# Rotary products with features on partitions, and their halves stacked by DMA

**Trace summary.** The page is one execution under the profiler, slowest core; times in us unless marked ns, Lnnn a source line. Parts: engine busy times, 40 slices in busy tenths (PEclk is TensorE's granted clock), DMA queues, the critical chain, the costliest instruction groups (busy, mean ns, idle before and its releaser), DMA issues.

```text
span 2345.4 us, 36186 instructions
## 1 busy us (share of the span) xinstructions
PE 2199.8 (94%) x12834; PEld 1869.2 (80%) x12834; DVE 1610.3 (69%) x5019; ACT 916.6 (39%) x2286; POOL 871.5 (37%) x1174
## 2 busy tenths in 40 slices
PE   5879999999999999999999999999999999999987
PEld 1258888788878888788888888788887888788876
DVE  4348776677776776677866777777766778667763
ACT  2225443344533444244434445334442444334441
POOL 2124333344334332443433442444424434444422
PEclk8889999999999999999999999999999999999997
DMA  8961222332232221322233222332222222332222
GB/s 325 373 207 42 77 77 104 120 115 77 78 135 97 79 82 68 122 100 77 84 122 133 77 77 95 118 104 77 77 99 105 94 90 86 143 91 85 84 65 106
DMA packets 80131, 256.23 MB, mean 109 GB/s; under 512 B 10097, under 2 KB 10257, under 8 KB 77905
## 3 DMA queue, kind: packets, MB, share of 16 engines
q1 hardware_dynamic: 76368, 242.00, 29.6%
q0 software_dynamic: 3584, 11.91, 1.4%
HBM read 222.81 MB, written 31.08 MB: 108 GB/s over the span
## 4 chain that ended last, share of the span: by engine, by line
PE 59%; DVE 23%; ACT 10%; issue 3%; DMA 3%; POOL 1%; SPq 0%; POOLq 0%; DVEq 0%
PE mb L483 12%; PE mb L485 12%; PE mb L484 11%; DVE pT L1228 4%; PE sk L483 4%; DVE sk L1211 4%; PE sk L485 4%; PE sk L484 4%; ACT pr L909 3%; PE mb L582 3%; PE mb L555 2%; DVE nb L1214 2%; DMA acc<-in_wmod 2%; PE sk L570 2%; PE sk L571 2%
## 5 line engine op out<-in xcount | busy, mean ns | idle before, releaser
L1688 POOL TENSOR_TENSOR pr<-pr,rsm 128x128 f32<-128x128 f32 (+3 forms) x512 | 369.6, 723 | 1021.5 <-DVE rsm L1222 1019.8
L909 ACT ACTIVATE pr<-sk,nb 128x128 f32<-128x128 f32 (+3 forms) x512 | 270.3, 528 | 466.2 <-DVE nb L1214 465.9
L916 ACT ACTIVATE pT<-mb 128x128 fp32r<-128x128 f32 (+3 forms) x512 | 212.6, 435 | 150.9 <-PE mb L582 141.5
L1211 DVE CUSTOM_DVE_ANT_0 sk<-sk,cst 128x128 f32<-128x128 f32 (+3 forms) x512 | 250.4, 489 | 8.4 <-PE sk L571 6.9
L1228 DVE TENSOR_TENSOR pT<-mb,pT 128x128 fp32r<-128x128 f32 (+3 forms) x512 | 237.4, 483 | 26.5 <-ACT pT L916 23.2
L1681 POOL TENSOR_TENSOR rr<-rr 128x256 f32<-128x256 f32 x256 | 191.4, 748 | 137.4 <-DVE rr L1180 134.3
L582 PE MATMUL mb<-cst,pr 128*128 128x128 f32 x1280 | 213.3, 276 | 14.3 <-DVE q L1143 9.5
L876 ACT ACTIVATE qa<-mb,qbg 128x512 fp32r<-128x512 f32 x128 | 87.7, 685 | 344.9 <-PE mb L485 189.1
L483 PE MATMUL mb<-wvo,cxT 128*128 128x512 f32 x512 | 211.6, 413 | 6.5 <-DVE acc L1242 3.2
L485 PE MATMUL mb<-wvo,cxT 128*128 128x512 f32 x512 | 202.2, 395 | 0.0
L484 PE MATMUL mb<-wvo,cxT 128*128 128x512 f32 x512 | 202.2, 395 | 0.0
(11 more groups left out here) (211 smaller groups left out, 5784.1 us busy)
## 6 DMA issues: line engine op xcount, KB each, us to landing
wvo<-wvo_d SPq DMA_DIRECT2D x33, 2048.0 KB, 7.9
wp<-wp_d SPq DMA_DIRECT2D x130, 384.0 KB, 3.2
wr<-wr_d SPq DMA_DIRECT2D x33, 780.0 KB, 4.3
xn<-in_x SPq DMA_DIRECT2D x16, 1024.0 KB, 9.2
pT<-base_d SPq DMA_DIRECT2D x8, 2048.0 KB, 7.5
rr<-in_heads_w SPq DMA_DIRECT2D x16, 576.5 KB, 8.1
cxT<-ff_d SPq DMA_DIRECT2D x8, 1056.0 KB, 10.3
wvo_d<-cxT SPq DMA_DIRECT2D x16, 512.0 KB, 8.4
```

The costliest lines, as they stand in the source:

```text
L909: nc.scalar.activation(pr[:, j % 2, o:o + w], sk[i][:, 0:w], ACT.Exp, bias=nb[:, j % 2, i:i + 1], scale=-1.0, accum_out=sm[:, j % 2, i:i + ...
L916: nc.scalar.activation(pTv[:, HI, 0:i + 1, i * P:(i + 1) * P], mb[pl.slot("m")][:, 0:w].rearrange("p (k n) -> p k n", n=P), ACT.Copy).then ...
L1211: nc.vector.tensor_tensor_reduce(ps, ps, maskt[:, S - w:S], -SCALE, 3.0e38, ALU.add, ALU.min, nmx[:, j % 2, i:i + 1]).then_inc(s_min, 1)
L1688: nc.gpsimd.tensor_tensor(pr[:, j % 2, o:o + w], pr[:, j % 2, o:o + w], rsm[:, j % 2, i:i + 1].broadcast_to([P, w]), ALU.mult).then_inc(p_ ...
```

**Old kernel.**

| what | before |
|---|---|
| median of three runs | 2348.47 us |
| the profiled execution's own time / its span | 2347.21 / 2345.4 us |
| PE (TensorE) busy | 2199.8 us (94%) x12834 |
| DVE (VectorE) busy | 1610.3 us (69%) x5019 |
| ACT (ScalarE) busy | 916.6 us (39%) x2286 |
| POOL (GpSimd) busy | 871.5 us (37%) x1174 |
| the chain that ended last | PE 59%, DVE 23%, ACT 10%, issue 3%, DMA 3%, POOL 1% |
| granted TensorE clock | 0.979 of full speed |
| DMA queue of SyncE | 242.00 MB, 29.6% of 16 engines |

**Task.**

```python
kv_c = x @ W_kvd + b_kvd                                  # 128 wide
keys_r = _apply_rope(heads(kv_c @ W_kr + b_kr, 64))
q_c = x @ W_qd + b_qd                                     # 384 wide
queries_r = _apply_rope(heads(q_c @ W_qr + b_qr, 64))
# _apply_rope: t1, t2 = halves of 32
#   concat([t1*cos - t2*sin, t2*cos + t1*sin])
scores = (queries_c @ keys_c^T + queries_r @ keys_r^T) / sqrt(192)
probs = softmax(where(causal, -1e9, scores))
```

**Change tried.** The weights of the rotary products are laid out on the host with the first halves of a group's four heads (128 columns) ahead of the second halves. `spin` makes one such half for all 512 tokens, features on partitions: nine matmuls of 512 columns for queries, three for keys, two halves each. VectorE adds the bias and multiplies by cosine and by sine in one instruction each; GpSimd subtracts and adds; ScalarE rounds the sum to the high part, GpSimd computes the rest. SyncE then stacks the halves of each head by four DMA transfers (`pack`) into the operands of the scores. The softmax shift of all 16 heads is one product and four small transposes for each batch (`shift`, `shiftT`), and the matmuls for bias rows go. The correction of the row maximum (`nb`) takes the shift as two scalars in place of a scalar and a tensor. The orders on the engines are rewritten to match; a few are changed further on ScalarE and VectorE. The program's DMA scratch is set to 2048.

```diff
-            def rotate(g, t, k, new=False):
-                tok = slice(t * P, (t + 1) * P)
...
+            def spin(n, kind, half, new=False):
+                ps = m_bank()
+                cols = slice(half * HF, (half + 1) * HF)
+                if kind == QQ:
...
                     for m in range(NM):
-                        three(ps[:, 0:QW], [qcT[:, hl, m, tok] ...], [wr[:, hl, m, :] ...], m == 0, False)
-                    nc.tensor.matmul(ps[:, 0:QW], selr[:, 0, :], brow[...])
+                        mm = three(ps[:, :], [wr[:, hl, m, cols] ...], [qcT[:, hl, m, :] ...], m == 0, m == NM - 1)
                 else:
-                    three(ps[:, 0:KW], [kvT[:, hl, tok] ...], [wk[...] ...], True, False)
-                    nc.tensor.matmul(ps[:, 0:KW], selr[:, 1, :], brow[...])
+                    mm = three(ps[:, :], [wk[:, hl, o:o + HF] ...], [kvT[:, hl, :] ...], True, True)
+            def shift():
+                for m in range(NM):
+                    mm = three(ps[0:NH, :], [gsp[:, hl, m, :] ...], [qcT[:, hl, m, :] ...], m == 0, m == NM - 1)
+            def shiftT():
+                for t in range(NT):
+                    mm = nc.tensor.transpose(ps[:, t * NH:(t + 1) * NH], sh[0:NH, t * P:(t + 1) * P], idf[0:NH, 0:NH])
-            def rope(j, k):
-                for t in range(NT):
-                    mm = nc.tensor.transpose(ps[:, t * P:(t + 1) * P], rq[:, k, t, j * P:(j + 1) * P], idf)
             def score(j, i, after_y=False):
                 if i == 0:
                     pe.wait_ge(m_free, pl.since(("q", j % 2)))
+                    pe.wait_ge(pack_in[j % 2], 64 * (pl.at("s") // (2 * NT) + 1))
# SyncE
+            def pack(n):
+                k, rows = n % 2, slice(n % GH * 32, (n % GH + 1) * 32)
+                sp.wait_ge(rot_lo, 4 * (n // GH + 1))
+                if n >= 2:
+                    sp.wait_ge(s_full, NT * (n - 1))
+                for l in range(2):
+                    to = slice(64 * l, 64 * l + 64)
+                    sp.dma_start(q2[to, k, :], qr[rows, l, :, :]).then_inc(pack_in[k], 16)
+                    sp.dma_start(kk[to, k, :, :], kr[rows, :, :, :]).then_inc(pack_in[k], 16)
+            def group(n, first, last, more):
...
+                    pack(h0 + 3)
+                    after_query(h0 + 2)
+                    after_project(n - 1)
+                if not last:
+                    after_spin(n + 1)
+                if not last or more:
+                    after_query(h0 + 3)
+                if not last:
+                    pack(h0 + 4)
+                    pack(h0 + 5)
+                    after_query(h0 + 4)
+                    after_query(h0 + 5)
+                    pack(h0 + 6)
# ScalarE
+            def spun(n, kind):
+                act.wait_ge(rot_sum, told["unit", kind, n])
+                for k in range(2):
+                    if n:
+                        act.wait_ge(pack_in[k], 128 * n)
+                for half in range(2):
+                    nc.scalar.activation(dst, tmp[:, kind, half, :], ACT.Copy).then_inc(rot_hi, 1)
# VectorE
-            def rotate(t, k):
-                nc.vector.tensor_tensor(a, v, cost..., ALU.mult)
-                nc.vector.tensor_tensor(r[:, :, 0:half], ..., ALU.mult)
-                if k == 0:
-                    nc.vector.tensor_scalar(cbn[:, t, :], ps[:, KW:QW], -SCALE, None, ALU.mult)
-                nc.vector.tensor_tensor(r[:, :, half:RD], ..., ALU.mult)
+            def spin(n, kind, half):
+                nc.vector.scalar_tensor_tensor(out=tmp[:, kind, half, :], in0=src, scalar=b, in1=cost, op0=ALU.add, op1=ALU.mult)
+                nc.vector.scalar_tensor_tensor(out=tmp[:, kind, 3 - half, :], in0=src, scalar=b, in1=sint, op0=ALU.add, op1=ALU.mult)
-            def rope(j, k): ...
-                nc.vector.scalar_tensor_tensor(out=nb[...], in0=nmx[...], scalar=cb[:, i, j:j + 1], in1=cb[:, i, j:j + 1], op0=ALU.add, op1=ALU.subtract)
+                nc.vector.tensor_scalar(nb[...], nmx[...], cb[:, i, h:h + 1], cb[:, i, h:h + 1], ALU.add, ALU.subtract)
# GpSimd
-            def rotate(t, k):
-                nc.gpsimd.tensor_tensor(o[:, :, 0, :], a, r, ALU.add)
-                nc.gpsimd.tensor_tensor(o[:, :, 1, :], a, r, ALU.add)
+            def spin_sum(n, kind):
+                nc.gpsimd.tensor_tensor(t[:, 0, :], t[:, 0, :], t[:, 2, :], ALU.subtract)
+                nc.gpsimd.tensor_tensor(t[:, 1, :], t[:, 1, :], t[:, 3, :], ALU.add)
+            def spin_lo(n, kind, half):
+                pool.wait_ge(rot_hi, told["unit", kind, n] - 1 + half)
+                nc.gpsimd.tensor_tensor(dst[LO], tmp[:, kind, half, :], dst[HI], ALU.subtract)
```

More of the change, by code:

```diff
@@ L48 @@
         "kv_row": dict(m=1),
-        "rotate": dict(m=1, ab=1),
-        "group": dict(grp=1),
+        "spin": dict(m=1),
+        "shift": dict(m=1),
+        "shiftT": dict(m=1),
         "query": dict(m=1, hi=1, qm=1),
-        "rope": dict(m=1, hi=1),
         "score": dict(s=1),
@@ L230, in build @@
         wp_in = [sem(f"wp_in{i}") for i in range(2)]
+        pack_in = [sem(f"pack_in{i}") for i in range(2)]
         wps_out = [sem(f"wps_out{i}") for i in range(2)]
@@ L263, in build @@
         JOBS.append((ffn_b, P, HID, 1, None, [(ff_d[:, :, NC * FW:NF], None, HID, 1)]))
[L265 to L272, removed]
+        JOBS.append((f_row, 1, HID + FW, 1, None, [(row_d[0:2, :].unsqueeze(0), None, HID + FW, 1)]))
         NJ = len(JOBS)
@@ L472, in _, with tell @@
             pl = Place()
+            def tell(*key):
+                told[key] = pl.at("m")
             def m_bank():
@@ L530, in rotate @@
                 else:
-                    if t == 0 and new:
+                    if new and half == 0:
                         pe.wait_ge(m_free, pl.since(("latent", NM)))
-                    three(ps[:, 0:KW], [kvT[:, hl, tok] for hl in (HI, LO)],
-                          [wk[:, hl, g * KW:(g + 1) * KW] for hl in (HI, LO)], True, False)
-                    nc.tensor.matmul(ps[:, 0:KW], selr[:, 1, :], brow[:, g * KW:(g + 1) * KW],
-                                     start=False, stop=True, skip_group_check=True).then_inc(m_full, 1)
@@ L537, in rotate @@
-                pl.done("rotate")
-            def query(j):
-                pe.wait_ge(wp_in[j % 2], pl.at("qm") * 8 + (8 if j % 2 else 16))
+                    o = n % NG * KW + half * HF
+                    mm = three(ps[:, :], [wk[:, hl, o:o + HF] for hl in (HI, LO)], [kvT[:, hl, :] for hl in (HI, LO)], True, True)
+                mm.then_inc(m_full, 1)
+                pl.done("spin")
+                tell("spin", kind, n, half)
+            def shift():
                 ps = m_bank()
@@ L545, in query @@
+            def query(n):
+                k = n % 2
+                pe.wait_ge(wp_in[k], 16 * (n // 2 + 1))
+                ps = m_bank()
+                for m in range(NM):
+                    mm = three(ps[:, :], [wp[:, k, hl, m, :] for hl in (HI, LO)], [qcT[:, hl, m, :] for hl in (HI, LO)], m == 0, m == NM - 1)
                 mm.then_inc(m_full, 1)
                 pl.done("query")
-                pl.mark(("q", j % 2), "m")
-            def rope(j, k):
-                ps = m_bank()
-                if j == 0 and k == 0:
-                    pe.wait_ge(rotated, pl.at("ab"))
-                for t in range(NT):
-                    mm = nc.tensor.transpose(ps[:, t * P:(t + 1) * P], rq[:, k, t, j * P:(j + 1) * P], idf)
-                mm.then_inc(m_full, 1)
-                pl.done("rope")
-                pl.mark(("q", j % 2), "m")
+                pl.mark(("q", k), "m")
+                tell("query", n)
@@ L596, in context @@
                 pl.mark("cx", "m")
+                if j == GH - 1:
+                    tell("context", pl.at("pg"))
             def project(t):
@@ L656, in _ @@
             query(1)
-            pe.wait_ge(sel_ready, 1)
-            pe.wait_ge(raw_lo, NJ)
-            pe.wait_ge(brow_in, 3 * 16)
-            for t in range(NT):
-                rotate(0, t, 0)
-                rotate(0, t, 1)
-            pl.done("group")
-            for j in range(2):
-                rope(j, 0)
-                rope(j, 1)
+            pe.wait_ge(g_lo, 1)
+            shift()
+            pe.wait_ge(raw_lo, EARLY + 1)
+            spin(0, KK, 0)
+            spin(0, KK, 1)
+            shiftT()
+            spin(0, QQ, 0)
+            spin(0, QQ, 1)
             pe.wait_ge(bias_ev, 1)
@@ L669, in _ @@
                 score(0, i)
-            def group(g, first, last, more):
+            def group(n, first, last, more):
+                h0 = GH * n
                 turn(0, 0)
@@ L699, in group @@
                     project(2)
-                    rope(3, 0)
-                    query(2)
-                    rope(3, 1)
+                    query(h0 + 2)
                     project(3)
-                    if not last:
-                        query(3)
-                    context(0)
+                if not last:
```

(225 more changed lines are left out.)

638 lines of the change are left out of this document (267 added, 371 removed).

**Outcome.** New time over old: 1.0057, so slower.

| what | before | after |
|---|---|---|
| median of five runs | 2348.47 us | 2361.39 us (2360.42 to 2362.39) |
| ratio to before, 95% interval | | 1.0057 [1.0042, 1.0072] |
| the profiled execution's span | 2345.4 us | 2358.6 us |
| PE (TensorE) busy, instructions | 2199.8 us, 12834 | 2117.3 us, 10860 |
| granted TensorE clock | 0.979 | 0.943 |

The account below looks back on a forecast made before the run. TensorE was taken to set the time. From 2348 us, 123 us of its work and 25 us of idle time came off and 36 us of exposed transfers were added: 2236 us; predicted 2240 us, range 2170 to 2310.

Parts of the forecast that it names:

- That TensorE sets the time, so that work taken from it counts: In the eight batches TensorE is busy 259.86 of 270 us, so work taken from it counts nearly in full.
- 123 us less of TensorE's work: Rotary products and transposes save 142 us over 32 groups; the new shift product and its transposes cost 19 us.
- 25 us less of its idle time: TensorE's waits for a bank behind transpose evictions, mostly at the ends of batches: 25 us gone.
- The pitch: Rotary products of one group: 24 matmuls of 512 columns at 0.23 us each, 5.6 us.
- the saving in a group: Rotary work of one group falls from 10.0 to 5.6 us, 4.4 us less in each of 32 groups.
- 2.4 for the shift of the softmax: New shift product, nine matmuls and four small transposes: about 2.4 us in each of eight batches.
- That each change of group exposes 1.5 us, 36 us in all: First head of the next group, three times a batch: TensorE waits 1.5 us for sums, remainders and transfers, 24 times.
- 5 us for the transfers of a head: Four transfers bring a head's halves to the score operands; estimated 5 us from a 384 KB load landing in 3.2 us.
- The way to slower that I named: Transfers read only 32 partitions and queue behind weight loads; 24 transitions expose 7 us or more, about 2368 us; slower given 0.07.

**Why the prediction was wrong.**

**The main cause.** The change removes about 180 us of work and waiting, and puts a wait in its place that costs 192 us: TensorE must wait for the DMA transfers that stack the rotary halves. With the transfers still issued but the scores reading a fixed tile (so that their rotary part is left out) and waiting for no transfer, the kernel took 2169.51 us, against 2348.47 before and 2361.39 after the change.

**That TensorE sets the time, so that work taken from it counts: right, and undersized.** I forecast 123 us less of TensorE's work and 25 us less of its idle time, 148 us; without the wait the measured gain is 179 us. The pitch gave the matmuls well: a group's rotary products take 5.76 us by the trace, forecast 5.6. So did the saving in a group: 4.4 us forecast, and from the first score of one group to that of the next the trace shows 56.19 us before and 51.87 without the wait, 4.3 less. The excess lies at the changes of batch, where the distance from the first score of a batch's last group to that of the next batch fell by 8.1 us (93.28 to 85.22; a group's 4.4, less 2.4 for the shift of the softmax, and an eighth of the 25 us of idle time make 5.1), and ahead of the very first score, which starts 17.4 us earlier (158.22 in place of 175.66). This last part the change couldn't have brought whole: the kernel without the wait waits for no rotary halves at all, and the kernel before waits 6.88 us there for GpSimd's sums.

**That each change of group exposes 1.5 us, 36 us in all: this is the step that failed.** I put 5 us for the transfers of a head against 5 us of other work (a context, a query product, transposes), and so hid nearly all. Three things were off.

- The transfers take longer to be usable. One queue issues four of them in 2.85 us, and the scores start 6.57 us after the first issue.
- The cover is smaller. The transfers start only when GpSimd's last remainder is done, which waits for ScalarE's copies, and these stand behind an exponential: the sums were there at 812.28 us, the copies began at 816.03, the transfers at 819.30. By then the context is done and 2.97 us of TensorE's work are left. Idle time: 3.60 us.
- The idle time costs a second time. After it the granted clock is 0.50 (1.2 of 2.4 GHz) for about 6.4 us, and the four scores of the head take 6.66 us. With 16 matmuls on constant operands put into the wait, the wait as long as before and the clock at 1.00, the same scores took 3.72 us, the time from group to group fell from 58.0 to 55.0 us, 3.0 less, and the kernel took 2301.34 us, 60 us less for nothing but the clock. The Trainium skill, "TensorE: Matmul & The Clock Gate", section "HAM oscillation — how this bites in real kernels", describes this: waits on DMA let the array fall back to half rate, and each stretch at half rate costs half its length. By that rule 6.4 us would cost an estimated 3.2 us; the trace agrees with its 3.0 us.

Together that is about 6 us at a change of group, where I had counted 1.5. With only the key transfers issued ahead, idle time fell to 0.32 us, the clock stayed at 1.00, the time from group to group fell from 58.0 to 51.9 us, and the kernel took 2230.98 us, 130 us less. For all 24 places I had counted 36 us.

**What I left out altogether: the starts of batches and of the kernel.** A new batch has to stack its first head too. The traces show a gap of 3.8 us there and a clock of 0.53 behind it, and at the very first score a wait of 16.0 us. By the trace the kernel with the key transfers issued ahead is as fast from group to group as the one that doesn't wait, so the 61 us by which it stays above it are mostly these; no run took them away alone.

**The way to slower that I named.** 7 us or more at 24 changes of group, giving 2368 us; measured 2361. The place was right, and I gave it too little chance; that the totals lie so close is in part luck. The idle time was 3.6 us and not 7; the clock and the starts of batches made up for that, and the saving that it was set against was 179 us and not 148. The reasons I put to it are not borne out: traffic cost nothing by itself (without any transfer the kernel took 2169.49 us, with all of them and no wait 2169.51 us), and at the change of group shown no weight load stood ahead of the transfers, the last having been issued 11 us before them (807.94 against 819.30 us). Whether reading from 32 partitions makes a transfer slow was not tried, nor whether the transfers of the second head, issued from 822.24 us on, slow those of the first.

**The correction of the row maximum** was not in my sum. It did not get cheaper: its 512 instructions took 273 ns each by the trace after the change, 262 before.

**What to carry to other kernels.**

When work on a saturated engine is replaced by a transfer, price the whole path from the last producer to the consumer (the order on each engine, each issue, the landing), and set it against what the consumer still has to do at that moment, not against all the work that stands near it in the program. Then add the clock: a gap of 3.6 us cost TensorE 3.0 us more behind it. A wait that repeats with the same length at the same place is worth a reordering before anything else: what was ready early (here the keys) can be sent early, and that turned 0.6% slower into 5.1% faster than before (ratio 0.9488).

**What the runs showed of the hardware that was not expected.**

- 101 MB more on one queue (339.08 against 238.38 MB) cost no time where nothing waited for it: 2169.51 us with the transfers, 2169.49 us without, at a DMA share of 0.53 and 0.31 in the stretch read.
- TensorE fell to half clock after an idle 3.60 us, and stayed at 1.00 after an idle 0.32 us at the same place of the program.
- Matmuls whose results nobody reads made the changed kernel faster: 16 of them in each of 24 waits took 60 us off.
